# Count tiles on four of every five steps of the edge loop

### Which function is being tuned?

```python
def _L0_gnn_ref(z, edge_index, edge_length, edge_attr, ...):     # L = 6
    C = 0.5 * (jnp.cos(edge_length * PI / CUTOFF) + 1.0)
    C = C * (edge_length <= CUTOFF) * (edge_length >= 0.0)
    h = z
    for l in range(L):
        W = ssp(edge_attr @ mlp_w1[l] + mlp_b1[l]) @ mlp_w2[l] + mlp_b2[l]
        W = W * C[:, None]
        xf = h @ conv_w1[l]
        msg = xf[src] * W
        agg = jax.ops.segment_sum(msg, dst, num_segments=N)
        x2 = agg @ conv_w2[l] + conv_b2[l]
        h = h + (ssp(x2) @ lin_w[l] + lin_b[l])
    return h

def _L1_gnn_ref(h, src, dst, W1, b1, W2, b2, eps):               # L = 3
    for l in range(L):
        agg = jax.ops.segment_sum(h[src], dst, num_segments=n)
        z = (1.0 + eps[l]) * h + agg
        hid = jnp.maximum(z @ W1[l] + b1[l], 0.0)
        h = hid @ W2[l] + b2[l]
    return h

x = _layernorm(x + _L0_gnn_ref(x, ...))
x = _layernorm(x + _L1_gnn_ref(x, ...))
```

### What does the change do?

The list of steps that carry a count tile is made in another way. Before, the tiles stand on the steps of the two unpermuted kinds first, and on some permuted steps where these are too few; a group of four is followed by the next tile on the next free step of the list. After, each group of four stands on four steps in a row and the fifth step has no tile, whatever kind of step that is. Both lists have 108 tiles, 52 ahead of step 72, 32 between 72 and 120 and 24 between 120 and 159. They begin:

```diff
 def count_steps():
-    bounds, steps = [1] + EARLY_STEP + [U], []
-    room = [(end - first - 6) // 4 * 4 for first, end in zip(bounds, bounds[1:])][:EARLY]
-    wanted = [4 * round(BG * n / sum(room)) for n in room]
-    wanted[0] += BT - sum(wanted)
-    for first, end, n in zip(bounds, bounds[1:], wanted):
-        free = range(first + 3, end - 2)
-        light = [i for i in free if i % M]
-        heavy = [i for i in free if not i % M]
-        extra = n - len(light)
-        if extra > 0:
-            light += [heavy[j * len(heavy) // extra] for j in range(extra)]
-        else:
-            light = [light[j * len(light) // n] for j in range(n)]
-        steps += sorted(light)
-    return steps
+    bounds, steps = [1] + EARLY_STEP, []
+    for first, end in zip(bounds, EARLY_STEP):
+        steps += [first + 3 + 5 * j + t for j in range((end - first - 5) // 5) for t in range(TPG)]
+    return steps[:BT]
 
 
 COUNT_STEP = count_steps()
-assert len(COUNT_STEP) == len(set(COUNT_STEP)) == BT
+assert len(COUNT_STEP) == BT
```

### What does the profiler show before the change?

One profiled execution on the slowest core, in us unless ns is written; L12 is line 12 of the kernel. 1 busy time (PEld: TensorE's weight loads), 2 busy tenths in 40 slices (PEclk: granted clock), 3 DMA queues, 4 the chain that ended last, 5 costly groups with the idle time before them and its releaser, 6 DMA issues.

```text
span 6336.4 us, 85605 instructions
## 1 busy us (share of the span) xinstructions
PE 4694.1 (74%) x25189; PEld 3543.6 (56%) x25513; DVE 3126.7 (49%) x8445; ACT 2213.8 (35%) x3696; POOL 2745.8 (43%) x2881
## 2 busy tenths in 40 slices
PE   0077778777787777777767777777777877777889
PEld 0065556656566555566655655656565656556644
DVE  4045555545555545555545555545555545555622
ACT  0033333333333333333333333333333433333422
POOL 5734444434444434444434444434444444444300
PEclk5588788888878888788878888878788878788899
DMA  5174333333333333333333333333333333333300
GB/s 196 42 252 113 92 93 95 95 91 91 92 92 96 95 91 93 90 92 96 94 86 93 94 89 95 91 90 94 91 94 93 97 89 95 88 91 90 90 15 9
DMA packets 334958, 596.76 MB, mean 94 GB/s; under 512 B 71210, under 2 KB 116724, under 8 KB 333716
## 3 DMA queue, kind: packets, MB, share of 16 engines
q1 hardware_dynamic: 221356, 394.88, 20.9%
q0 software_dynamic: 91200, 184.45, 11.2%
q10 hardware_dynamic: 21928, 11.64, 0.6%
HBM read 529.92 MB, written 60.77 MB: 93 GB/s over the span
## 4 chain that ended last, share of the span: by engine, by line
PE 43%; another core or an unknown queue 20%; DVE 14%; issue 11%; ACT 4%; POOL 3%; DVEq 3%; DMA 1%; SPq 0%; ACTq 0%; POOLq 0%
PE ps_h L808 10%; PE ps_w L707 10%; PE ps_a L722 8%; PE ps_a L719 4%; POOL permuted L579 3%; PE ps_pair L915 3%; DVE aggT L1428 2%; DVE ex_msg L1447 2%; PE ps_a L696 2%; DVE hid L1575 2%; PE ps_pair L734 2%; DVEq L366 1%; ACT xc L1083 1%; DVE pair_hot L1496 1%
## 5 line engine op out<-in xcount | busy, mean ns | idle before, releaser
L590 POOL DMA_INDIRECT rows<-node_table,src_all x2646 | 2515.0, 951 | 3015.7 <-DVE ex_msg L1447 1870.9
L1081 ACT ACTIVATE xc<-ps_h 128x512 f32<-128x512 f32 x1008 | 600.7, 596 | 2893.2 <-PE ps_h L808 1272.2
L707 PEld LDWEIGHTS ps_w<-edge_w,hid 128*128 128x128 f32 x8064 | 1234.3, 225 | 598.7 <-issue 598.2
L808 PE MATMUL ps_h<-buffers,edge_w 112*128 112x512 f32 x2016 | 1331.1, 748 | 68.6 <-DVE hid L1575 49.6
L707 PE MATMUL ps_w<-edge_w,hid 128*128 128x128 f32 x8064 | 1279.2, 311 | 124.7 <-ACT ps_w L1046 85.9
L1575 DVE SCALAR_TENSOR_TENSOR hid<-xc,ps_h 128x512 f32<-128x512 f32 x1008 | 690.6, 685 | 1283.8 <-remote 569.8
L722 PE MATMUL ps_a<-hot,ex_msg 128*128 128x32 f32 x5376 | 852.1, 307 | 379.4 <-DVE aggT L1435 226.8
L722 PEld LDWEIGHTS ps_a<-hot,ex_msg 128*128 128x128 f32 x5376 | 786.3, 225 | 408.7 <-issue 396.6
L1083 ACT ACTIVATE xc<-xc,half_col 128x512 f32<-128x512 f32 x1008 | 727.7, 722 | 33.4
L734 PE MATMUL ps_pair<-pair_hot,low_hot 128*128 128x128 bf16 (+1 forms) x1002 | 249.1, 310 | 603.0 <-DVE counts L1504 465.2
L1046 ACT COPY ps_w<-seed_rows 128x512 f32<-128x512 f32 x1008 | 589.7, 585 | 190.1 <-DVE ex_msg L1447 134.0
(11 more groups left out here) (231 smaller groups left out, 3207.0 us busy)
## 6 DMA issues: line engine op xcount, KB each, us to landing
buffers<-in_attr SPq DMA_DIRECT2D x672, 224.0 KB
buffers<-src_select SPq DMA_DIRECT2D x336, 256.0 KB
buffers<-attr_permuted SPq DMA_DIRECT2D x336, 224.0 KB
rows<-node_table,src_all POOLq DMA_INDIRECT x2646
permuted<-aggT SPq DMA_DIRECT2D x13, 896.0 KB, 18.2
hid<-permuted SPq DMA_DIRECT2D x56, 208.0 KB
counts<-in_rec SPq DMA_DIRECT2D x4, 2652.0 KB, 34.5
hi_mid<-node_table SPq DMA_DIRECT2D x6, 1280.0 KB
```

Of the source, the lines that this page charges most:

```text
L590: pool.indirect_dma_start(out=rows[:, use % RS, t * F:(t + 1) * F], out_offset=None, in_=table[:, :], in_offset=bass.IndirectOffsetOnAxis( ...
L707: mm = pe.matmul(ps_w[u % 2][:, t * F:(t + 1) * F], hid[:, u % 2, t * P:(t + 1) * P], edge_w[:, EW_W2:EW_W2 + F], start=False, stop=(t == ...
L808: pe.matmul(ps_h[i % 2][:, :], edge_w[0:G1, EW_W1:EW_W1 + F], attr[:, i % AS, :], start=True, stop=True).then_inc(mm1_done[i % M], 1)
L1081: act.activation(xc[:, u % 2, :], ps_h[u % 2][:, :], ACT.Exp).then_inc(exp_done, 1)
```

### How long did it take before?

| what | value |
|---|---|
| median of 3 executions | 6358.26 us (6352.71 to 6385.54) |
| profiled execution, its own time | 6338.16 us |
| its span in the profile | 6336.4 us |
| granted TensorE clock, mean of the span | 0.811 |
| TensorE matmul (PE) busy | 4694.1 us, 74% |
| TensorE weight load (PEld) busy | 3543.6 us, 56% |
| VectorE (DVE) busy | 3126.7 us, 49% |
| GpSimd (POOL) busy | 2745.8 us, 43% |
| ScalarE (ACT) busy | 2213.8 us, 35% |
| stretch of the six layers' loops | about 507 to 5974 us of the span, some 911 us a layer |

### What did the forecast say?

The prediction took a ring of the four matmul stages, the count tile and VectorE's work as the bound; 170 to 255 us saved, less about 25 us, gave 6,175 us, range 6,050 to 6,320 us.

### Faster or slower?

New time over old: 0.9741, so faster.

The changed kernel took 6196.02 us (median of 10 executions, 6146.72 to 6232.19) against 6361.47 us of the kernel before beside it (10 executions): a ratio of 0.9741, 95% interval 0.9707 to 0.9774. On a second chip the same pair gave 0.9715 (0.9674 to 0.9755). It is faster by some 165 us.

The account below looks back on a forecast made before the run.

Parts of the forecast that it names:

- The term that was too large: At count-tile boundaries: waits of 5.5 us fall, saving 2.0 to 2.5 us a boundary, 84 to 102 times, 170 to 255 us.
- The kind of the step: At TensorE's count-tile wait: long waits (7.82 us) fall to about 3 us, short ones (2.37 us) nearly to nothing.
- the 25 us: Taken off the saving: 22 tiles more a layer come to steps with VectorE's four masks of 354 ns.
- The rival: Edge loop: 132 tiles delay VectorE about 1.0 us each, stops return in full at the aggregation; about 6,450 us; slower 0.07.
- The first half: At the aggregation: the stops return there in full, as those of 226.8 us do now.
- The second half: On mask-loaded steps: 132 tiles delay VectorE's softplus and window additions by about 1.0 us each.

### Why was the prediction right, and where its sizes were off?

**The main cause.** In the kernel before, TensorE stood 465.2 us before count tiles, waiting for VectorE to add the last four tiles to the counts and so empty the one PSUM bank. VectorE did this at the very end of its step, behind the softplus, and where the next four tiles began on the next step (17 of 26 boundaries in a layer), TensorE wanted the bank in that same step. All 84 of the waits fell there. In the traces TensorE's matmuls stand in the order of the program, so the aggregation and the next first product stood too, and with them ScalarE and VectorE. Such a step took 10.49 us, counted from the modelled end of one first product to the next. The change leaves a free step there; the wait fell to 57.1 us, the same steps took 6.03 us, and the kernel took 0.974 of the time. The prediction said that TensorE asks for the bank in the step in which VectorE empties it, and that a free step lets TensorE run on to the next first product meanwhile; both were so.

One of the long ones among these waits went like this in the kernel before (the wait of 7.82 us that ends at 1732.35):

```profile
1722.54 1.10 PE L808 MATMUL ps_h<-buffers,edge_w 112*128 112x512 f32 x2
...
1729.32 0.60 ACT L1081 ACTIVATE xc<-ps_h 128x512 f32<-128x512 f32 x1 [6.98 <-remote]
...
1730.70 0.69 DVE L1575 SCALAR_TENSOR_TENSOR hid<-xc,ps_h 128x512 f32<-128x512 f32 x1 [1.63 <-ACT xc L1083]
1731.35 0.85 DVE L1504 TENSOR_TENSOR counts<-counts,ps_pair 128x672 f32 x1
```

The first product (L808) ends by the profile at 1723.64, ScalarE begins on it 5.7 us later, VectorE finishes the softplus (L1575) and only then adds (L1504), and TensorE stands for most of it.

**What the runs showed.** With the free step put inside the group instead of between groups, tiles still on four of every five steps, the whole gain was lost (ratio 1.000, 563.7 us of waits). With the old list, its 17 boundaries a layer without a free step all in place, and the addition alone moved to the head of VectorE's step, the whole gain was there (0.974, 29.4 us of waits). With the list that had lost the gain, the same move brought it back (0.972). So neither the spread of the tiles nor the free step matters by itself: what cost is that the addition stood behind the softplus of the step in which TensorE asked for it. The softplus needs the first product of its own step by way of ScalarE, and a wait behind it hands TensorE's lead of a step back to that chain.

**The term that was too large.** The prediction let each boundary without a free step gain 2.0 to 2.5 us of its wait of 5.5 us: a long wait would become a stop of about 3 us at the aggregation, which stands right behind the count tile, and a short one would go. Less 25 us for tiles on the steps with VectorE's four masks, that made 183 us in all, or 1.8 us a boundary. Measured, it is (6361 - 6196) / 102 = 1.6 us, all effects together: 291 of the 408 us that left the count tile came back as waits at the aggregation (378.8 to 670.2 us), 71%, where the prediction had let 55 to 64% come back (3.0 to 3.5 of 5.5 us). The kind of the step was right. Call a first product late when ScalarE begins on it more than 1.5 us after its modelled end. 47 of the 84 waits fell in steps with a late first product, 7.8 us each, and 37 in others, 2.7 us each; a stop at the aggregation in a step with a late first product took 2.5 us before and 2.6 us after. What was too small is their number: they rose by 104, from 142 to 246, where 47 long waits had stood. For the 25 us, whose size the prediction did not work out, the runs show nothing: with the early addition the old list took 6079 us and the changed list, with 22 more tiles a layer on those steps, 6097 us on the same chip, and the two intervals overlap.

**The rival.** The strongest way to the other side was that the stops return at the aggregation in full and that 132 tiles on the steps with the four masks delay the softplus by 1.0 us each, for about 6,450 us; by its own terms that is 6358 + 132, some 6,490 us. The first half was real in kind and not in size: 291 us of 408 us. The second half no run shows (6079 against 6097 us, as above).

**Why so much came back.** In both traces TensorE's matmuls release the other engines late, in stops of several microseconds. Most of the old wait came with such a stop: 365.8 of the 465.2 us before count tiles lie in steps with a late first product, for the softplus, and the addition behind it, waited for that product. Without the wait TensorE meets these stops at the aggregation: 650.9 of its 704.9 us there (permuted groups and others together) lie in such steps after the change, 350.2 of 405.0 us before. One stop in the changed kernel, in the timeline of all engines:

```profile
1445.41 0.98 PE L711 MATMUL ps_a<-hot,ex_msg 128*128 128x32 f32 x8
...
1446.22 1.10 PE L797 MATMUL ps_h<-buffers,edge_w 112*128 112x512 f32 x2
...
1453.25 0.32 SPq L532 DMA_DIRECT2D buffers<-in_attr  x1
1453.26 0.60 ACT L1070 ACTIVATE xc<-ps_h 128x512 f32<-128x512 f32 x1 [7.12 <-remote]
1453.31 0.19 DVE L1424 TENSOR_TENSOR aggT<-aggT,ps_a 128x32 f32 x1 [2.24 <-remote]
...
1453.65 1.89 PE L711 MATMUL ps_a<-hot,ex_msg 128*128 128x32 f32 x8 [1.88 <-DVE aggT L1424]
```

SyncE and ScalarE wait here for the first product (L797), VectorE for the aggregation (L711). The modelled ends of the two are 1447.3 and 1446.4, and all three engines go on within 0.06 us of each other at 1453.25. So the delay lies with these matmuls or their signals, and not with the engines that wait; "remote" is how the profile writes a release that comes long after the modelled end. The Trainium skill (Perfetto Trace Analysis, Tensor Engine Instruction) says that a matmul's end in the profile is estimated from its size, and that its semaphore goes out only when PSUM has acknowledged the write; the trace agrees that the two can part, here by 5.9 us for the first product. Over the six layers 250 of 1008 first products were late before (1,196 us together) and 313 after (1,451 us). With the free step inside the group, where TensorE waited most before count tiles (563.7 us), 212 were late (890 us, on another chip): where one wait shrinks, more stops are met, though that the one makes the other is argued and not shown. Four in five fell on the first product of a permuted group before, three in four after. Fixed addresses for the picked-row product, without its register loads, left them (346 times, 1,371 us), and the time too (0.974, one execution). Nor does code loading line up with most of them: a transfer of either of the two instruction queues starts within 1.5 us of the modelled end of 7 to 17% of the late first products, before and after, and of 10 to 15% of the others. What holds the matmuls or their signals stays open.

**The clock.** Behind this stop TensorE came back at half its clock. In the changed kernel the granted clock was 1.00 in the stretch 1440 to 1446 us, where TensorE was busy throughout, and 0.50 in 1453.6 to 1458 us, behind the stop (columns: stretch, length, busy us and instructions of PE, PEld, DVE, ACT and POOL, granted clock, DMA share, GB/s):

```profile
1440.00:1446.00 6.00, 6.00 (x46) 4.98 (x44) 3.65 (x9) 3.95 (x7) 3.39 (x4) 1.00 0.36 99
1453.60:1458.00 4.40, 4.35 (x14) 3.35 (x15) 3.94 (x12) 2.12 (x4) 0.00 (x0) 0.50 0.17 52
```

The aggregation takes 0.98 us at the one level and 1.89 us at the other. The Trainium skill (TensorE: Matmul & The Clock Gate, Part 1) names the two levels, 1.2 GHz after idling and 2.4 GHz when busy; the trace agrees in both (1.00 and 0.50). Not every late first product is followed by the lower level: in the 2 us from ScalarE's start the mean granted clock was under 0.6 for 195 of the 313 late ones, and for 160 of the 695 others. The mean over the span rose from 0.811 to 0.824; how much of the 165 us that is was not separated, but the busy time of TensorE's matmuls, in which a faster clock would show, fell by 12.7 us only.

### What carries over to other kernels?

When one buffer is filled by one engine and emptied by another, look at where in the emptying engine's program the emptying stands: behind work that depends on the current step of the filling engine, it closes a loop and costs the lead that double buffers elsewhere were meant to give. Here moving one instruction from the end of a step to its head was worth as much (2.6%) as a free step between groups, and the two together no more. Take the saving from the waits that remain, not from the one that goes: of 408 us of waits removed, 291 us reappeared at the next group of matmuls. And look at what the longest of the waits that go are made of: 47 of 84 held a late first product, which a free step does not remove.

### What was not expected of the hardware?

ScalarE began on a first product more than 1.5 us behind its modelled end 39 to 56 times a layer of 168 steps, by 4.5 us in the median and under 6.5 us in nine of ten such cases, and in the stop shown above three engines went on at once while later matmuls were already recorded as started. And the same kernel differs by 2% between chips: the kernel before took 6361, 6228 and 6350 us on three of them, each within 1% of its own median, so a gain of this size can only be read from runs on one chip. The granted clock differed too: 0.816 to 0.825 in the executions on the chip with 6228 us, 0.810 to 0.815 on that with 6350 us.
